# Memory attention: every engine's step put into another order, one table set for the softplus, and expert logits computed in column tiles

## What was changed

In the attention all four engines get another order within the step. On TensorE the four pairs of gate products, which stood behind the second layer, are spread in front of it: pair 0 behind the projections, pair 1 and the two rate products between the turns of the last result, pair 2 just ahead of the second hidden layer, pair 3 behind the second scores; the new state comes behind the second hidden layer. The two rate products are split, and each waits for the read of a gate pair, since they share banks with these. VectorE reads gates 0 and 1 in between the convolution's taps, right behind the gradients. GpSimd makes MIX ahead of the output powers. On ScalarE Abs, Exp and Ln move from behind the output norms to between the state copies and the output norms, and one table set, loaded by hand, serves both Exp and Ln; a second load brings back the set of Silu ahead of the first layer. The last step gets a function of its own, without the parts that it never ran.

In the experts the logits of four of the five token tiles are computed transposed, each in a column tile of 32 with the gate weights held, copied by ScalarE and turned back by one transpose within the second expert's up products; the fifth tile's stay as they were. They use the centred gate weights, which the kernel has from the first routing. The pieces of the next weights move by one place.

```diff
@@ -461,8 +463,10 @@
                                 ALU.subtract).then_inc(turned_split, 1)
 
             def shifted_logits(g):
-                dve.wait_ge(logits_done, g + 1)
-                v.tensor_copy(lg[:], ps[:, 5, 0:PT * E].rearrange("p (i e) -> p i e", e=E)).then_inc(lg_copied, 1)
+                dve.wait_ge(lg_turned, g + 1)
+                v.tensor_copy(lg[:, 0:PT - 1, :],
+                              ps[:, 5, P:2 * P].rearrange("p (i w) -> p i w", w=GATE_COLS)[:, :, 0:E])
+                v.tensor_copy(lg[:, PT - 1, :], ps[:, 5, 2 * P:2 * P + E]).then_inc(lg_copied, 1)
...
@@ -585,6 +590,10 @@
                 s.copy(normedT[:, :, n], src)
                 s.copy(normedT_high[:, :, n], src).then_inc(turned_copied, 1)
 
+            def logits_along(g):
+                act.wait_ge(logits_done, g + 1)
+                s.copy(along[:], ps[:, 5, 0:P]).then_inc(lg_along, 1)
...
@@ -606,13 +615,16 @@
                         high_piece(g, DOWN[1], f)
                 for f in range(KF):
                     relu(g, 1, f, first)
-                    if f == 2:
+                    if f == 0:
+                        logits_along(g)
+                    elif f == 4:
...
@@ -640,11 +652,19 @@
                 pe.wait_ge(turned_copied, TURNS * g + TURNS)
                 if not first:
                     pe.wait_ge(lg_copied, g)
-                for j in range(PT):
-                    for k in range(KH):
-                        last = mm(ps[:, 5, j * E:(j + 1) * E], normedT[:, k, j * P:(j + 1) * P], t["gate_w"][:, k, :],
-                                  start=(k == 0), stop=(k == KH - 1))
+
+                for k in range(KH):
+                    for j in range(PT - 1):
+                        mm(ps[j * GATE_COLS:(j + 1) * GATE_COLS, 5, 0:P], t["gate_c"][:, k, :],
+                           normedT[:, k, j * P:(j + 1) * P], start=(k == 0), stop=(k == KH - 1))
+                for k in range(KH):
+                    last = mm(ps[:, 5, 2 * P:2 * P + E], normedT[:, k, (PT - 1) * P:PT * P], t["gate_c"][:, k, 0:E],
+                              start=(k == 0), stop=(k == KH - 1))
                 last.then_inc(logits_done, 1)
+
+            def turn_logits(g):
+                pe.wait_ge(lg_along, g + 1)
+                nc.tensor.transpose(ps[:, 5, P:2 * P], along[:], t["ident"][:]).then_inc(lg_turned, 1)
 
...
                     for k in range(KH):
                         m, n = slice(f * P, (f + 1) * P), slice(i * CAP, (i + 1) * CAP)
+                        if i == 1 and f == 2 and k == 0:
+                            turn_logits(g)
                         last = passes(ps[:, 2 + (KF * i + f) % 3, 0:CAP], weights.high[UP[i]][:, k, m],
                                       weights.low[UP[i]][:, k, m], normedT_high[:, k, n], normedT_low[:, k, n],
...
@@ -1057,12 +1079,17 @@
         def _(pool):
             g = nc.gpsimd
 
-            def prep(c, very_first):
+            def query_decay(c, very_first):
                 pool.wait_ge(ab_ready, c + 1)
                 pool.wait_ge(q_conv, TAPS * c + TAPS)
                 if not very_first:
                     pool.wait_ge(pre2_made, c)
                 g.tensor_tensor(QAB[:], Q[:], AB[:], ALU.mult).then_inc(qab_ready, 1)
+
+            def mix(c, very_first):
+                pool.wait_ge(ab_ready, c + 1)
+                if not very_first:
+                    pool.wait_ge(state_made, c)
...
@@ -1118,24 +1145,26 @@
                 gradient_norm(c)
                 if norm_too:
                     norm(c + 2)
+                if not last:
+                    mix(c + 1, False)
                 output_power(c, 0)
                 if not last:
-                    prep(c + 1, False)
-                if not last:
+                    query_decay(c + 1, False)
                     residual(c, par, 0)
                 output_power(c, 1)
                 if last:
                     return
+                residual(c, par, 1)
                 if norm_too:
                     hidden(c + 1, 1 - par, False)
-                residual(c, par, 1)
 
             setup()
             first_norm(0)
...
             def convolve(c, par):
-                lanes = [(KV[par], raw_kv, conv_kv, kv_conv), (Q, raw_q, conv_q, q_conv)]
+                lanes = [(Q, raw_q, conv_q, q_conv), (KV[par], raw_kv, conv_kv, kv_conv)]
                 for n in range(1, TAPS - 1):
-                    for lane in lanes:
-                        tap(c, lane, n)
-                tap(c, lanes[0], TAPS - 1)
+                    tap(c, lanes[0], n)
...
 
-            def step(c, par, first, last, norm_too=True):
-                if not last:
-                    split_turned(c + 1)
...
+            def step(c, par, first, norm_too=True):
+                split_turned(c + 1)
                 if first:
...
-                    decay_scans(c)
+                    decay_scans(c, True)
                 else:
                     slope_of(c)
                     output_mean(c - 1, 1)
                     residual(c)
+                    softplus(c, par)
                     gated_output(c - 1, 1 - par, 1)
                 gradient_norms(c, par)
+                if norm_too:
+                    stats_of(c + 2)
+                if first:
+                    softplus(c, par)
                 thetas(c, par)
                 gradients(c, par)
-                if norm_too:
-                    stats_of(c + 2)
-                if not last:
-                    convolve(c + 1, 1 - par)
-                if not last:
-                    convolve_rest(c + 1)
+                gates(c + 1, 1 - par, (0,), first)
+                convolve_first(c + 1, 1 - par)
+                gates(c + 1, 1 - par, (1,), first)
+                convolve(c + 1, 1 - par)
+                convolve_rest(c + 1)
+                momentum_scans(c + 1)
                 decayed_hidden(c)
-                if not last:
-                    momentum_scans(c + 1)
+                carry_scans(c + 1, False)
                 second_scores(c, par)
-                if not first:
-                    logits(c - 1)
-                if not last:
-                    carry_scans(c + 1, False)
-                    gates(c + 1, 1 - par, (0, 1), first)
-                    memory_scans(c + 1, False)
-                    gates(c + 1, 1 - par, (2, 3), first)
-                    ends(c + 1, 1 - par, first)
-                    decay_scans(c + 1)
-                if last:
-                    earlier_marks(c)
-                output_mean(c, 0)
+                gates(c + 1, 1 - par, (2, 3), first)
+                memory_scans(c + 1, False)
+                decay_scans(c + 1, False)
+                ends(c + 1, 1 - par, first)
                 if norm_too:
                     keys(c + 1, 1 - par, False)
-                if not last:
-                    scores(c + 1)
-                    key_norms(c + 1, 1 - par)
+                if not first:
+                    logits(c - 1)
+                output_mean(c, 0)
+                scores(c + 1)
+                key_norms(c + 1, 1 - par)
                 gated_output(c, par, 0)
...
+            def momentum_rates(c):
                 act.wait_ge(rates_made, 2 * c + 2)
                 for n, _, other in SIDES:
                     s.activation(lead[other, n, 0:1], wide(A)[other, n, 0:1], ACT.Copy, bias=0.5, scale=0.45)
                 s.activation(eta[:, :, 1:], wide(A)[:, :, 1:], ACT.Copy, bias=0.5, scale=0.45).then_inc(eta_ready, 1)
 
-            def thetas(c, par, first):
+            def magnitudes(c, par, first):
                 act.wait_ge(gate_read, 4 * c + 4)
                 if not first:
                     act.wait_ge(t_sum, c)
                 s.activation(theta_log[:], GATES[par][:, :, H:], ACT.Abs).then_inc(t_abs, 1)
+
+            def exponentials(c):
                 act.wait_ge(t_abs, c + 1)
                 s.activation(theta_log[:], theta_log[:], ACT.Exp, scale=-1.0).then_inc(t_exp, 1)
+
+            def logarithms(c):
                 act.wait_ge(t_exp, c + 1)
                 s.activation(theta_log[:], theta_log[:], ACT.Ln, bias=1.0).then_inc(t_ln, 1)
+
+            def softplus_table():
+                s.preload_act_table_set("natural_log_exp_and_others")
+
+            def silu_table():
+                s.preload_act_table_set("silu_and_others")
 
...
 
-            def step(c, par, first, last, load=True, final=False):
-                if not last:
-                    turned(c + 1, False, load)
...
+            def step(c, par, first, load=True, final=False):
+                turned(c + 1, False, load)
...
                 if not first:
                     hidden_turned(c, par, first)
                 gradients(c)
                 if first:
-                    thetas(c, par, True)
-                if not last:
-                    kv_projection(c + 1)
+                    softplus_table()
+                    magnitudes(c, par, True)
+                    exponentials(c)
```

(262 more changed lines are left out.)

66 lines of the change are left out of this document (40 added, 26 removed).

## The computation

```python
x = x + 0.5 * ffn(layernorm(x))      # 8192 tokens, 8 experts, F = 1024, top 1, at most 320 tokens each
x = x + attn(layernorm(x))
x = x + 0.5 * ffn(layernorm(x))

# ffn: probs = softmax(tokens @ gate_w); the token goes to the argmax expert:
#      probs[e] * (relu(t @ w1[e]) @ w2[e])
# attn: k, v, q = causal conv of 4 taps of x @ W{k,v,q}.T;  D = 64
alpha = (sigmoid(x @ aW.T + ab) * 0.1).mean(-1)
eta   = (sigmoid(x @ eW.T + eb) * 0.9 + 0.05).mean(-1)
theta = (softplus(x @ tW.T + tb) * 0.1).mean(-1)
for each chunk of 128 positions:
    g = grad of sum((silu(k @ W1.T) @ W2.T - v) ** 2) at the state W = (W1, W2) of the chunk's start
    g = 0.1 * g, clipped to norm 1, for each position
    S_t = eta_t * S_(t-1) - theta_t * g_t ;  W_t = (1 - alpha_t) * W_(t-1) + S_t
    out_t = silu(q_t @ W1_t.T) @ W2_t.T
out = rmsnorm(out @ Wo.T) * norm_g * (x @ gW.T + gb)
```

## The kernel as it stood

| | |
|---|---|
| time, median of 3 | 820.23 us (819.89, 820.23, 826.31) |
| profiled execution, its own time | 823.57 us |
| its span, first to last instruction | 821.6 us |
| mean granted TensorE clock | 0.915 of full speed |
| busy: TensorE / VectorE / ScalarE / GpSimd | 85% / 73% / 54% / 29% |
| TensorE busy in the steady attention, 300 to 540 us | 55 to 56 of each 60 us |
| VectorE there | 48 to 52 of each 60 us |

### Profiler output for the unedited kernel

How to read it: one execution, slowest core, us unless ns; L and a number is a source line. 1 busy time by engine, 2 the same in 40 slices (tenths; PEclk the granted TensorE clock), 3 DMA queues, 4 the chain that set the end, 5 groups by cost and what they waited for, 6 DMA issues and landing times. The chain is left out here.

```text
span 821.6 us, 15661 instructions
## 1 busy us (share of the span) xinstructions
PE 696.8 (85%) x5689; PEld 607.5 (74%) x5689; DVE 598.8 (73%) x1361; ACT 447.5 (54%) x1103; POOL 241.7 (29%) x201
## 2 busy tenths in 40 slices
PE   5459999996988989899898998989948269999996
PEld 2258899995767778788787887878837048999995
DVE  1859777851699878888888887888764659877761
ACT  1515547550556686665866658666362426556550
POOL 0053511204214061340713407133061044612202
PEclk9769999998898989899998999989979659999999
DMA  8949814522301013040220402203002714714300
GB/s 337 420 130 338 282 60 178 185 49 84 103 2 52 1 52 104 2 154 2 71 87 14 140 2 83 75 2 103 2 27 77 254 40 161 269 49 189 121 14 33
DMA packets 58227, 89.30 MB, mean 109 GB/s; under 512 B 6960, under 2 KB 49072, under 8 KB 58032
## 3 DMA queue, kind: packets, MB, share of 16 engines
q1 hardware_dynamic: 46176, 70.28, 24.7%
q0 software_dynamic: 3840, 10.49, 3.9%
q10 hardware_dynamic: 8144, 7.61, 2.9%
HBM read 74.73 MB, written 22.02 MB: 118 GB/s over the span
## 5 line engine op out<-in xcount | busy, mean ns | idle before, releaser
L635 PE MATMUL ps<-moe_normedT_high,weights_high_up 128*128 128x320 f32 x256 | 86.1, 336 | 6.8 <-DVE moe_normedT_low L460 5.0
L636 PE MATMUL ps<-moe_normedT_low,weights_high_up 128*128 128x320 f32 x256 | 82.9, 324 | 0.0
L637 PE MATMUL ps<-moe_normedT_high,weights_low_up 128*128 128x320 f32 x256 | 82.8, 323 | 0.0
L1108 POOL TENSOR_TENSOR att_o_rs<-att_o_mean,minus_half 128x4 f32<-128x4 f32 x16 | 17.2, 1076 | 211.0 <-DVE att_o_mean L1360 211.0
L488 DVE SCALAR_TENSOR_TENSOR moe_hidden_low<-ps,moe_hidden_high 128x256 fp32r<-128x256 f32 x128 | 53.8, 421 | 34.2 <-ACT moe_hidden_high L598 29.6
L635 PE MATMUL ps<-weights_high_down,moe_hidden_high 128*128 128x256 f32 x256 | 73.2, 286 | 0.0
L637 PE MATMUL ps<-weights_high_down,moe_hidden_low 128*128 128x256 f32 x256 | 71.4, 279 | 0.0
L636 PE MATMUL ps<-weights_low_down,moe_hidden_high 128*128 128x256 f32 x256 | 71.3, 279 | 0.0
L635 PEld LDWEIGHTS ps<-moe_normedT_high,weights_high_up 128*128 128x128 f32 x256 | 51.5, 201 | 10.7 <-issue 4.9
L576 ACT CAST weights_high_down<-weights_raw_down 128x256 fp32r<-128x256 f32 x96 | 35.0, 406 | 44.6 <-DMA weights_raw_down<-in_w 37.7
L597 ACT ACTIVATE moe_shared<-ps 128x64 f32<-128x64 f32 x128 | 28.8, 225 | 52.4 <-PE ps L637 47.4
(11 more groups left out here) (298 smaller groups left out, 2100.8 us busy)
## 6 DMA issues: line engine op xcount, KB each, us to landing
weights_raw_up<-in_w SPq DMA_DIRECT2D x16, 1024.0 KB, 10.1
weights_raw_down<-in_w SPq DMA_DIRECT2D x16, 1024.0 KB, 5.9
first_xt<-in_xT SPq DMA_DIRECT2D x8, 1024.0 KB, 7.7
weights_rows<-x SPq DMA_DIRECT2D x8, 1024.0 KB, 5.5
out_x<-weights_rows SPq DMA_DIRECT2D x8, 1024.0 KB, 4.4
weights_rows<-x ACTq DMA_DIRECT2D x7, 1024.0 KB, 5.4
weights_rows<-x SPq DMA_DIRECT2D x2, 512.0 KB, 4.3
weights_raw_up<-in_w_x SPq DMA_DIRECT2D x1, 768.0 KB
```

What stands on the lines that cost most here:

```text
L635: mm(dst, high_l, high_r, start=start, stop=False)
L636: mm(dst, high_l, low_r, start=False, stop=False)
L637: return mm(dst, low_l, high_r, start=False, stop=stop)
L1108: g.tensor_tensor(o_rs[:, n], o_mean[:, n], t["minus_half"][:, n], ALU.pow).then_inc(o_rs_ready, 1)
```

## Forecast, written ahead of the run

The prediction took seven attention steps, bound by handovers between engines in program order with no engine full, to set the time. From 820 us it took 28 for attention and 4 for experts: 788 us, range 766 to 812.

## Timing with the edit

Slower: a run takes 2.0% more time than it did.

| | before | after |
|---|---|---|
| median of 10 runs each | 824.09 us | 840.55 us |
| ratio after / before | | 1.0199 (95% 1.0172 to 1.0226) |
| span of the profiled execution | 821.6 us | 835.9 us |
| mean granted TensorE clock there | 0.915 | 0.91 |

The change made the kernel 2% slower; 788 us had been forecast. The 820.23 us that the forecast started from is the median of three executions of the kernel before; over ten it is 824.09 us.

The account below looks back on a forecast made before the run.

Parts of the forecast that it names:

- two handovers: Attention step: one on ScalarE, one on VectorE, removed; side by side, so the longer counts: about 4 us a step, 28 us.
- the softplus ahead of the first layer on ScalarE: Attention: Abs, Exp, Ln and two table loads, 4.4 us ahead of the first layer, move to where ScalarE is idle.
- the wait for eta: Attention, VectorE: rates come earlier, so its 2.95 us wait goes and the scans behind it come sooner.
- TensorE's wait for P1: Attention: TensorE waits 2.53 us for P1 before turning x; P1 was to come sooner.
- the strongest way to a slower kernel: Attention: rates and third gate pair wait for VectorE's reads, holding the second layer; 837 us; slower by over 1% 0.09.
- the first step: Attention: said to gain little, yet among the seven steps counted at about 4 us each.
- The forecast's floor for TensorE: Attention step: distance to the fullest engine caps the gain; estimated 44 us for TensorE with less of the reduced clock.
- the logits in column tiles: Experts: ten logit products at about 1.3 us become about 0.7; eight pairs save some 4 us.
- its row of seven: Experts: profile row read as seven logit products taking 0.93 us, hence ten about 1.3.

## Looking back

### Why the forecast of a gain was wrong

**The main cause.** The reordered attention lets TensorE run its gate and rate products earlier than VectorE reads their banks. In each of five steady steps TensorE stood 2.9 to 3.2 us ahead of the rate products, waiting for VectorE's read of the first gate pair, and then ran 12.4 us at a granted clock of 0.50 to 0.59: in one of them the two pairs of rate products took 3.37 and 3.78 us instead of 1.98 each. The step went from about 51 to about 57 us. Two runs show it. With VectorE's statistics of the chunk after next (3.6 us) moved from ahead of the gradients to behind the gate reads, and nothing else touched, the kernel took 796.43 us instead of 840.55: the wait was 0.6 us in five steps instead of 15.2, and the clock behind it 1.00. With VectorE's order left as changed and the wait only filled with 13 products that nobody reads, it took 812.92 us.

**The wait and the clock are two prices.** By these two runs the clock is the larger: 840.55 - 812.92 = 28 us came back when only the clock was held up, and 812.92 - 796.43 = 16 us more when the wait went, with whatever else the moved statistics brought. The Trainium skill ("TensorE: Matmul & The Clock Gate", section "HAM oscillation — how this bites in real kernels") describes a loop whose wait for data in each turn throttles the engine anew, so that the cost is paid in every turn. The trace agrees: the clock was 0.50, 0.52 or 0.59 behind each of the five waits.

**The step of the forecast that failed.** The forecast took two handovers out of the step: the softplus ahead of the first layer on ScalarE, and on VectorE the wait for eta together with TensorE's wait for P1 (the weighted scores, which VectorE makes at the end of the step). It counted 4 us a step for them, 7 x 4 = 28 us, and its sum put the new handover, VectorE's late read of the gate banks, at nothing. In its place the runs showed the wait of some 3 us and the low clock behind it: the five steady steps became 5.0 to 6.8 us longer. It had seen the new one: it named the wait of the rates and the third gate pair for VectorE's reads behind the gradients as the strongest way to a slower kernel. But it gave a slower kernel a chance of 0.09, and it did not lay VectorE's new order beside TensorE's. That its time for that case, 837 us, is near the 840.55 measured is partly luck: it is 7 steps at a net 3 us with no price for the clock, where the six steps measured lost 25.9 us with the clock's price in it, and both the attention's end and the experts were shorter than it had them. What it needed was at hand: in the diff the statistics, 3.6 us in the trace, stand between the norms and the gradients, and the gate read behind both.

**What was right.** The handovers that were to go did shrink. ScalarE's stretch from the output squares to the end of the first layer fell from 8.9 to 5.7 us: 3.2 won and not 4.4, since the copies of the Gram product (0.74 us) and 0.33 us of idle time ahead of them now stand in it; the load of the Silu set (1.28 us) stood in it before too. VectorE's wait for eta fell from 2.9 to between 0.3 and 2.1 us, and with the statistics moved none of over 0.1 us is left. TensorE's wait for P1 fell from 2.53 to 0.58 us, and the 16 transposes behind it from 3.62 to 1.94, at a granted clock of 1.00 and no longer 0.56; but two turns of x in five steps still wait 2.5 to 2.8 us, for nothing that the profile shows. The first step, where the new wait is short (0.80 us) and the clock stayed at 1.00, got 4.2 us shorter; the forecast had counted the first step among the seven at 4 us and also said that it gains little.

**The size of the gain.** Even with the wait gone the steady step takes 48.9 to 49.9 us, against 50.4 to 51.6 before: 1.7 us won on average (49.3 against 51.0), not 4. There TensorE is busy 48.61 of 49.07 us. The forecast's floor for TensorE, 44 us a step, was too low: that is what 47.37 us of busy time come to at the mean clock of 0.93 (47.37 x 0.93 = 44.1), with the new order's own cost at nothing. The split rates add 2 us (1.98 + 1.98 against 1.99 for all four products issued together). Where the rest of the distance to 48.61 us comes from was not separated.

**The experts.** The forecast had 4 us for the logits in column tiles; with this part alone the kernel took 815.41 us, 8.9 under the kernel before. From the first logit product to the next up product a pair now takes 1.04 us and not 2.14: 1.1 us won, where 0.6 had been counted. The sum had read its row of seven as seven of the ten products, at 0.93 us; the trace holds 20 records for the ten, and the row shows the last seven of them. The price of the clock was left out: in four of the eight pairs the granted clock was 0.78 to 0.86 over the 4.24 us from the first logit product, and with column tiles it is 1.00 in all eight. A pair in which it had fallen went from 34.71 to 32.34 us; one in which it had not fallen took 33.28 us before. Against this gain stands a first pair that is 2.9 us longer, where TensorE now waits 2.94 us for ScalarE.

**What stays open.** GpSimd's scaled hidden layer holds up one VectorE operation in each steady step by about 1.5 us. With GpSimd's order put back the kernel took 835.24 us, and another VectorE operation was held up in place of the first; its own share of the loss was not separated. By itself it does not bring the wait: with the statistics moved, the operation held up still takes 1.76 us in every steady step, and the wait is gone.

### What to carry to other kernels

When products move ahead in an engine that works in program order, lay the new order of the engine that frees their buffers beside it and compare the times at which the two reach the same buffer: here TensorE was ready at 423.36 us, and VectorE's read ran from 425.51 to 426.32 us. Where the granted clock falls behind a wait of TensorE, price it as the wait plus the work behind it at the lower clock: here 16 and 28 us in the whole kernel. Before taking a reorder back, look for the one operation in front of the late read: moving 3.6 us of statistics turned 2% slower into 3.4% faster.

### What the runs showed of the hardware that was not expected

- The clock can fall without any idle time: over the 4.24 us that begin with the ten logit products of a pair, each with 128x128 weights and 8 moving columns, the granted clock was 0.80, TensorE busy all the while. It fell so in four of the eight pairs of the kernel before, and in none of eight with column tiles of 128 columns.
- Four rate products on the two halves of the array's rows take 1.99 us when issued together, whether the halves alternate or come one after the other; two on one half alone take 1.98 us. The Trainium skill ("TensorE: Matmul & The Clock Gate", section "Part 3: Packing small matmuls — row/col tiling") says that products on different row tiles run at the same time; the trace agrees, and adds that the halves need not alternate in the program.
- A VectorE operation on 128x8 took 1.76 us instead of 0.17. In the changed kernel it ran from 417.51 to 419.27 us, and GpSimd's operation from 417.33:

```profile
417.33 1.92 POOL L1104 TENSOR_TENSOR att_hid_m<-att_hid,att_ENDS 128x1024 f32<-128x1024 f32 x1
```

  Both read two operands from SBUF. The Trainium skill ("SBUF — State Buffer", section "Who interferes with whom") says that such a pair contends, since VectorE's second input comes through a read interface that it shares with GpSimd. The trace agrees: VectorE's operation, begun later, ends at 419.27 us beside GpSimd's 419.25.
